# Eight stages of four transformer layers: semaphores cleared in three groups, one row read moved to the second Block

## The chip, the cores and the metric

The kernel runs on the 8 cores of one Trainium2 chip. Each core works on its own four of the 32 sequences and the cores never talk to each other. The metric is device time in microseconds of the slowest core. The median of three runs of the kernel before is 694.8 us (694.4 to 695.3).

## The reference

The input is x of 32 sequences, 256 tokens and 128 features, in fp32. Four layers follow each other, each of the form half a feed-forward, attention, half a feed-forward, all of them with a residual and a layer norm ahead:

```
x = x + 0.5 * ffn_l(layernorm(x))
x = x + attn_l(layernorm(x))
x = x + 0.5 * ffn_l(layernorm(x))        for l = 0, 1, 2, 3
```

- Layer 0: the feed-forward is one product with weights of +1 and -1, a scale, a bias and a clip at 100; the attention has 16 heads with relative positions.
- Layer 1: the feed-forward picks one of 8 experts by its score; the attention looks at a window of 16-token rows, mixes the heads with a 16 x 16 matrix and weighs the values.
- Layer 2: the feed-forward has a shared expert and the best 2 of 16 experts with gates; the attention has one head.
- Layer 3: the feed-forward is gated, 384 wide, with integer weights; the attention has 16 heads of 8 features with `elu + 1` features: the weight is the product of the rotated features divided by the product of the plain ones, a 256 x 256 quotient per head, then times the values.

## The kernel before, in words

**Stages.** `network` (lines 119 to 196) builds one straight program. Its twelve steps are joined into the eight stages of `STAGES`, numbered 1, 3, 4, 5, 6, 7, 10 and 11: attention 0 with the feed-forward ahead of it (1), feed-forward 1 clipped onto the end of layer 0's (3), attention 1 (4), feed-forward 1 again (5), the experts of layer 2 (6), attention 2 (7), attention 3 with two feed-forwards ahead of it (10), and the last feed-forward (11). Activations stay in SBUF, in `x_all`, from the first stage to the last. All of a core's four sequences go through a stage before the next one starts.

The stages allocate 79, 33, 34, 31, 27, 33, 83 and 12 of them, in the order of `STAGES` (counted in the code). `weight2` (256 bytes of each partition) is allocated at stage 3, as are the four tensors of `folds`, which are given up at stage 5.

**Attention 3** (`att3`, lines 2013 to 2681) is the one stage with two Blocks, one straight behind the other without a clear. The first (line 2241) works through the experts of layer 2 and the feed-forward ahead of the attention, and prepares the first sequences' features. The queries and keys are split into three bf16 parts and written to `parts_dram` in HBM (`write`, lines 2220 to 2223), then read back with the heads laid out as matmul operands (`read`, lines 2225 to 2239). A read is named by sequence `t`, by `kind` (0 for the plain features, of which the denominators are made, 1 for the rotated ones, of which the numerators are made) and by `half` of the heads; it is six `dma_start`s on SP, in turn for `q_rows` and `k_rows`:

```
for a in range(PARTS):
    ...
    sp.dma_start(q_rows[block_rows, kind, slots, :]...).then_inc(arrived, 16)
    sp.dma_start(k_rows[block_rows, kind, slots, :]...).then_inc(arrived, 16)
```

SP issues in order; a wait of one holds all behind it. In the first Block SP has a write and three reads of sequence 0: (kind 0, half 0), (kind 1, half 0), (kind 0, half 1). In the second Block (line 2454) it has the last read of sequence 0, then for each of the sequences 1 to 3 two writes, each waiting for POOL's `split`, and four reads. On TensorE, turn `p` of a sequence makes the numerators of heads 2p and 2p + 1, the denominators for turn p + 2 and the values of turn p - 2. `denominators` waits for the rows at p = 0 and p = 4, `numerators` likewise. The first Block ends with ScalarE's logarithms and exponentials of the first denominators (`inverses`, lines 2172 and 2176) and TensorE's first two pairs of denominators.

Of the kernel before, what the change touches and what calls it, by code (L numbers as in the profile page):

```python
# [18 lines left out]
P = 128  # L19
# [7 lines left out]

HEAD_ORDER = [4 * group + member for member in range(4) for group in range(4)]
STAGES = [1, 3, 4, 5, 6, 7, 10, 11]

HANDED = 4

# [86 lines left out]
def network(nc, ins, out):  # L119
    NB = ins["L0_attn_x"].shape[0]  # L120
    x_dram = ins["L0_attn_x"].rearrange("b (h p) d -> p (b h) d", p=P)
    out_dram = out.rearrange("b (h p) d -> p (b h) d", p=P)
    ctx = ExitStack()
    with ctx:
        def sb(name, shape, dt=F32):
            return ctx.enter_context(nc.sbuf_tensor(name, shape, dt))

        psum = ctx.enter_context(nc.psum_tensor("bank", [P, 8 * 512], F32))
        bank = [psum[:, 512 * i:512 * (i + 1)] for i in range(8)]
        x_all = sb("x_all", [P, NB * 2 * P])  # L130
        wt = sb("wt", [P, NWT, P])
        const = sb("const", [P, CONST_AT["pick_expert"][0]])
        bias_row = sb("bias_row", [P, NBIAS * P])
        ones_row = sb("ones_row", [1, P])
        col = sb("col", [P, 16])
        er_win = sb("er_win", [P, S])
        xn = sb("xn", [P, HANDED, P])
        power = sb("power", [P, HANDED])
        eps = sb("eps", [P, HANDED])
        scale_rows = sb("scale_rows", [P, P])  # L140
        bias_rows = sb("bias_rows", [P, P])
        mix = sb("mix", [P, HEADS, 8])
        wqkv1 = sb("wqkv1", [P, 3, 8, P])
        wout1 = sb("wout1", [P, 8, P])
        wg2 = sb("wg2", [P, 16, 64])
        wu2 = sb("wu2", [P, 16, 64])
        wd2 = sb("wd2", [P, 9, P])
        sgu2 = sb("sgu2", [P, 2, P])
        wr2 = sb("wr2", [P, 16])
        wqkv3 = sb("wqkv3", [P, 3 * P])  # L150
        wout3 = sb("wout3", [P, P])
        ffn_xT = sb("ffn_xT", [P, 2, 4 * P])
        chosen = sb("chosen", [P, 2, 4, 8])
        wT = sb("wT", [48, 2, 4 * P], BF16)
        pick = sb("pick", [48, 8 * P], BF16)
        parts = sb("parts", [P, 4, 8, 16])
        parts_dram = nc.dram_tensor("parts_dram", [NB, 2, 2, 3, DK, HEADS, S], BF16, kind="Internal").ap()
        g = dict(locals())

        def c(name):  # L160
            a, n = CONST_AT[name]
            return const[:, a:a + n]

        g["c"] = c
        stored, rest_loaded = Signal(nc, "stored"), Signal(nc, "rest_loaded")
        at = CONST_AT["pick_expert"][0]
        last_late = (ins["ffn3_w"], ins["const"][0:48, at:at + 8 * P])
        early, next_late, rest_late = loads(ins, g)

        stages = [ffn0, att0, ffn0, ffn1, att1, ffn1, ffn2, att2, ffn2, ffn3, att3, ffn3]  # L170
        names = ["ffn0_0_", "att0_1_", "ffn0_2_", "ffn1_3_", "att1_4_", "ffn1_5_", "ffn2_6_", "att2_7_", "ffn2_8_", "ffn3_9_", "att3_10_", "ffn3_11_"]
        opens = {1: Plain, 2: None, 4: Route1, 5: Route2, 7: Route2, 9: None, 10: Plain}
        for n in STAGES:
            g["hands_on"] = n != STAGES[-1]
            if n == 3:
                g["weight2"] = sb("weight2", [P, 4, 16])
                folds = ctx.enter_context(ExitStack())
                g["fold_qk"] = folds.enter_context(nc.sbuf_tensor("fold_qk", [P, HEADS, P], F32))
                g["fold_vo"] = folds.enter_context(nc.sbuf_tensor("fold_vo", [P, HEADS, P], F32))
                g["strips"] = folds.enter_context(nc.sbuf_tensor("strips", [P, 2, S // 16, ROOM], F32))  # L180
                g["strip_q"] = folds.enter_context(nc.sbuf_tensor("strip_q", [P, S // 8, HEADS, 8], F32))
            if n == 5:
                folds.close()
            g["opened"], g["opens"] = n - 1 in opens, opens.get(n)
            with nc.cleanup_on_exit():  # L185
                if n == 1:

                    att0(nc, g, NB, names[n], True, early, next_late, rest_late, rest_loaded, ins["att0_wqx"])
                elif n == 3:
                    ffn1(nc, g, NB, names[n], True, last_late, clipped=True)  # L190
                elif n == STAGES[-1]:
                    ffn3(nc, g, NB, names[n], True, (out_dram, stored))
                elif n == 5:
                    ffn1(nc, g, NB, names[n], True)
                else:
                    stages[n](nc, g, NB, names[n], True)

def loads(ins, g):

    wt, const, col, wd2 = g["wt"], g["const"], g["col"], g["wd2"]

    def consts(*names):
        a, z = CONST_AT[names[0]][0], sum(CONST_AT[names[-1]])
        return const[:, a:z], ins["const"][:, a:z]

    def turned(n, count, name):
        return wt[:, n:n + count, :], ins[name]

    early = [consts("ident"), turned(WF0, 1, "L0_ffn_weights"), (g["scale_rows"][:, :], ins["L0_ffn_scale"]), (g["bias_rows"][:, :], ins["L0_ffn_bias"])]  # L210
    next_late = [turned(WQ0, 4, "att0_w"), (g["er_win"][:, :], ins["L0_attn_Er"]),
                 (col[:, 0:15], ins["col"]), consts("head_of", "step8"), (g["bias_row"][:, :], ins["bias_row"])]
    rest_late = [consts("cos", "rank16"), turned(WE1, 8, "L1_ffn_expert_w"), (wt[:, GW1, 0:8], ins["L1_ffn_gate_w"]),
            (g["wqkv1"][:, :, :, :], ins["L1_attn_w_qkv"]), (g["mix"][:, :, :], ins["L1_attn_w_th"]), consts("window"),
            (g["wout1"][:, :, :], ins["L1_attn_w_out"].rearrange("(t p) d -> p t d", p=P)),
            (g["wg2"][:, :, :], ins["L2_ffn_Wg"]), (g["wu2"][:, :, :], ins["L2_ffn_Wu"]),
            (wd2[:, :, :], ins["L2_ffn_Wd"]), (g["sgu2"][:, :, :], ins["L2_ffn_Sgu"]), (g["wr2"][:, :], ins["L2_ffn_Wr"]),
            turned(WQ2, 3, "L2_attn_W_qkv"),
            (g["wqkv3"][:, :], ins["L3_attn_w_qkv"]), (g["wout3"][:, :], ins["L3_attn_w_out"])]
    return early, next_late, rest_late  # L220
# [1792 lines left out]
def att3(nc, g, NB, pre, handed):  # L2013
# [4 lines left out]
    with ExitStack() as ctx:  # L2018
        sb = lambda name, shape, dt=F32: ctx.enter_context(nc.sbuf_tensor(name, shape, dt))
# [205 lines left out]
        def read(sp, t, kind, half):  # L2225
            slots = slice(half * PAIRS, (half + 1) * PAIRS)
            arrived = rows_in[kind][half].sem
            sp.wait_ge(written[kind].sem, written[kind].at(t + 1, 0))

            if t >= 1:  # L2230
                sp.wait_ge(num_ps.sem, num_ps.at(t - 1, (half + 1) * PAIRS // 2))

            for a in range(PARTS):
                block_rows = slice(a * PARTS * DK, (a + 1) * PARTS * DK)
                sp.dma_start(q_rows[block_rows, kind, slots, :].rearrange("r h i -> r (h i)"),
                             store[t, kind, 0, a, :, slots, :].rearrange("d h i -> d (h i)").unsqueeze(1).broadcast_to([DK, PARTS, PAIRS * S])).then_inc(arrived, 16)
                sp.dma_start(k_rows[block_rows, kind, slots, :].rearrange("r h i -> r (h i)"),
                             store[t, kind, 1, :, :, slots, :].rearrange("b d h i -> d b (h i)")).then_inc(arrived, 16)

        with nc.Block() as block:
# [86 lines left out]
            @block.sync  # L2328
            def _(sp):
                write(sp, 0, 0)  # L2330
                read(sp, 0, 0, 0)
                read(sp, 0, 1, 0)
                read(sp, 0, 0, 1)

            @block.scalar
            def _(act):
# [117 lines left out]
        with nc.Block() as block:  # L2454
# [99 lines left out]
            @block.sync  # L2554
            def _(sp):

                read(sp, 0, 1, 1)
                for t in range(1, NB):
                    for kind in range(2):
                        write(sp, t, kind)  # L2560
                    for half in range(2):
                        for kind in range(2):
                            read(sp, t, kind, half)
# [498 lines left out]
```

## Time and profile before

| | us |
|---|---|
| median of 3 runs (lowest, highest) | 694.8 (694.4, 695.3) |
| the profiled execution, its own time | 692.74 |
| its span, slowest core (6) | 690.1 |
| its spans on the other cores | 686.6 to 689.3 |
| TensorE busy, share of the span | 591.3, 86% |
| VectorE busy | 442.4, 64% |
| ScalarE busy | 294.1, 43% |
| POOL busy | 234.4, 34% |

The busy times are those of the page, which is of a core with a span of 689.1 us; all rows below are of core 6 unless they name another. The profile is of one execution; its times count from the first instruction of a core's program. Busy time leaves out what an engine's sequencer does: waits, drains, clears and the issue of DMAs. These stand in the rows with a q behind the engine (POOLq, SPq). PEld is TensorE's load of weights, which overlaps the matmuls.

### The profile page before, as it was taken

What the parts mean: (1) busy time and instruction counts of PE and PEld (TensorE: products, weight loads), DVE (VectorE), ACT (ScalarE), POOL (GpSimd) and SP (SyncE); (2) the same over time, 40 slices, a digit from 0 to 9 for tenths busy, and PEclk for the clock granted to TensorE, in tenths of its full rate; (3) what the DMA queues carried; (4) which work ended last, traced back from release to release, by engine and by line L of the source; (5) the groups of instructions that cost most, each with busy time, mean ns of one, the idle gap of its engine ahead of it and who ended that gap; (6) DMA issues with size and microseconds to landing.
All of it is one profiled execution on the core that took longest, in us unless ns stands there. A gap on an engine that the chain in (4) does not pass through costs nothing. (4 is left out here: it accounts for less than half of the span.)

```text
span 689.1 us, 13635 instructions; the slowest of 8 cores (686.6 to 690.1 us)
## 1 busy us (share of the span) xinstructions
PE 591.3 (86%) x5336; PEld 408.6 (59%) x5336; DVE 442.4 (64%) x1040; ACT 294.1 (43%) x614; POOL 234.4 (34%) x206
## 2 busy tenths in 40 slices
PE   3799999979978999989499987699996698989887
PEld 2676767648767877878355555455553353544444
DVE  6686657736564443636867735666754789788965
ACT  1276766604344335320222333133243584756531
POOL 2323752001021111201323421133236488786640
PEclk9899999968999999999889999699998798999999
DMA  6800120010000000000000000000002332234101
GB/s 203 268 3 20 53 70 3 2 46 2 0 3 2 1 2 2 2 2 1 0 1 0 1 0 0 2 1 0 1 1 80 116 101 94 93 92 119 44 1 30
DMA packets 17374, 25.22 MB, mean 37 GB/s; under 512 B 1904, under 2 KB 13040, under 8 KB 17184
## 3 DMA queue, kind: packets, MB, share of 16 engines
q1 hardware_dynamic: 15472, 23.45, 11.2%
q10 hardware_dynamic: 1840, 0.92, 0.5%
q8 instruction: 42, 0.69, 0.4%
q14 instruction: 20, 0.16, 0.1%
HBM read 20.43 MB, written 3.93 MB: 35 GB/s over the span
## 5 line engine op out<-in xcount | busy, mean ns | idle before, releaser
L2529 POOL TENSOR_TENSOR att_w_fix<-att_miss,att_w 128x512 f32<-128x512 f32 x48 | 65.7, 1383 | 29.2 <-DVE att_w L2486 29.2
L1615 DVE TENSOR_REDUCE att_low<-bank 128x4 f32<-128x1024 f32 x32 | 39.1, 1223 | 29.9 <-PE bank L1884 29.7
L1792 ACT ACTIVATE att_prob<-bank,att_low 128x256 f32<-128x256 f32 x128 | 50.2, 476 | 14.3 <-DVE att_low L1615 11.4
L2205 PE MATMUL bank<-att_q_rows,att_k_rows 72*128 72x256 bf16 x256 | 40.4, 290 | 16.1 <-DVE att_miss L2475 9.7
L2807 POOL TENSOR_TENSOR att_moved<-att_masked,att_low 128x392 f32<-128x392 f32 x16 | 13.5, 842 | 101.9 <-DVE att_low L2738 101.9
L2205 PEld LDWEIGHTS bank<-att_q_rows,att_k_rows 72*128 72x128 bf16 x256 | 22.3, 101 | 37.9 <-issue 14.1
L1878 PE MATMUL bank<-att_k,att_q_heads 64*64 64x256 f32 x512 | 40.2, 389 | 1.4 <-DVE att_q_steps L1573 0.7
L2172 ACT ACTIVATE att_inv<-bank 128x512 f32<-128x512 f32 x64 | 34.8, 598 | 14.2 <-PE bank L2205 14.2
L2343 ACT ACTIVATE att_th<-bank 128x512 f32<-128x512 f32 x24 | 14.3, 597 | 60.4 <-PE bank L2414 53.2
L783 PE MATMUL bank<-wt,ffn_xT 128*128 128x128 f32 x256 | 34.8, 296 | 3.5 <-PEq L185 3.5
L2176 ACT ACTIVATE att_inv<-att_inv 128x512 f32<-128x512 f32 x64 | 37.0, 636 | 0.0
L2628 PE MATMUL bank<-att_w,att_v 128*32 128x256 f32 x256 | 36.3, 408 | 0.8 <-ACT att_oT L2569 0.8
L1898 PE MATMUL bank<-const,att_prob 128*128 128x128 f32 x256 | 36.0, 284 | 1.0 <-DVE att_probT L1609 1.0
L783 PEld LDWEIGHTS bank<-wt,ffn_xT 128*128 128x128 f32 x256 | 32.9, 209 | 4.4 <-issue 4.0
L2628 PE MATMUL bank<-att_w_fix,att_v 128*32 128x256 f32 x192 | 34.3, 388 | 0.9 <-POOL att_w_fix L2529 0.9
L2475 DVE SCALAR_TENSOR_TENSOR att_miss<-bank,att_inv 128x512 f32<-128x512 f32 x48 | 31.3, 680 | 5.2 <-ACT att_inv L2176 5.2
L2947 PE MATMUL bank<-fold_vo,att_aT 128*128 128x128 f32 x256 | 32.0, 286 | 2.4 <-ACT att_aT L2841 0.9
L2250 DVE SCALAR_TENSOR_TENSOR att_hid<-att_th,bank 128x512 f32<-128x512 f32 x24 | 16.4, 683 | 26.3 <-ACT att_th L2343 26.3
L2947 PEld LDWEIGHTS bank<-fold_vo,att_aT 128*128 128x128 f32 x256 | 30.7, 201 | 4.3 <-issue 3.0
L2309 POOL TENSOR_TENSOR att_hid<-att_hid,att_share 128x512 f32<-128x512 f32 x16 | 20.4, 1274 | 37.1 <-DVE att_hid L2252 37.0
L1898 PEld LDWEIGHTS bank<-const,att_prob 128*128 128x128 f32 x256 | 28.3, 144 | 6.2 <-issue 2.6
L801 PE MATMUL bank<-strips,fold_qk 128*128 128x256 f32 x128 | 31.6, 396 | 0.3 <-ACT strip_q L807 0.3
(417 smaller groups left out, 1379.4 us busy)
## 6 DMA issues: line engine op xcount, KB each, us to landing
att_q_rows<-parts_dram SPq DMA_DIRECT2D x48, 96.0 KB
att_k_rows<-parts_dram SPq DMA_DIRECT2D x48, 96.0 KB
parts_dram<-att_parts SPq DMA_DIRECT2D x7, 384.0 KB, 2.6
att_q_again<-att_q_dram SPq DMA_DIRECT2D x8, 256.0 KB
wqkv<-in_L_attn_w_qkv_dram SPq DMA_DIRECT2D x1, 1536.0 KB, 10.3
const<-in_const_dram SPq DMA_DIRECT2D x1, 588.0 KB, 4.0
wd<-in_L_ffn_Wd_dram SPq DMA_DIRECT2D x1, 576.0 KB, 7.7
ffn_raw_int<-in_ffn_w_dram SPq DMA_DIRECT2D x1, 576.0 KB, 3.8
```

The source lines that it names most:

```text
L783: last = pe.matmul(bank[:, k * P:(k + 1) * P], g["ffn_xT"][:, t, k * P:(k + 1) * P], g["wt"][:, WE1 + e, :], start=True, stop=True)
L801: last = pe.matmul(dst[:, m * S:(m + 1) * S], g["fold_qk"][:, 2 * w + m, :], g["strips"][:, t % 2, :, KEYS - 16:KEYS], start=True, stop=True)
L1615: dve.tensor_reduce(low[:, u % 2, :], unit_b[u % 2].rearrange("p half two c -> p (half two) c"), AX.X, ALU.max, negate=True).then_inc(low_ ...
L1792: last = act.activation(prob[:, u % 2, two, half, :], unit_b[u % 2][:, half, two, :], ACT.Exp, bias=low[:, u % 2, 2 * half + two:2 * half ...
L1878: pe.matmul(unit_b[u % 2][cols, half, two, :], q_heads[rows, t % 2, 4 * u + 2 * two + m, :, :].rearrange("p h i -> p (h i)"), k[rows, t % ...
L1898: last = pe.transpose(flip_b[two][:, (2 * j + half) * P:(2 * j + half + 1) * P], prob[:, u % 2, two, half, j * P:(j + 1) * P], c("ident"))
L2172: act.activation(inv[:, n % 4, :], den_b[n % DEN][:, :], ACT.Ln).then_inc(logged.sem, 1)
L2176: act.activation(inv[:, n % 4, :], inv[:, n % 4, :], ACT.Exp, scale=-1.0).then_inc(inverted.sem, 1)
L2205: last = pe.matmul(banks[e][:, j * S:(j + 1) * S], k_rows[:, kind, 2 * p + e, j * P:(j + 1) * P], q_rows[:, kind, 2 * p + e, :], start=Tru ...
L2529: pool.tensor_tensor(flat(w_fix[:, place % 4]), miss[:, n % 4, :], flat(w[:, n % 6]), ALU.mult).then_inc(w_pool.sem, 1)
L2628: last = pe.matmul(o_b[32 * grp:32 * grp + 32, 0:S], v[:, t % 2, j, at:at + 32], src, start=(m == 0 and j == 0 and term == 0), stop=(m == ...
L2947: last = pe.matmul(out_ps[:, k * P:(k + 1) * P], aT[:, h, k * P:(k + 1) * P], g["fold_vo"][:, h, :], start=(h == 0), stop=(h == H - 1))
```

## The change

- `CLEARED = (1, 5, 10)` names the stages ahead of which a new clean-up begins. The stages 1, 3 and 4 share one, 5, 6 and 7 the second, 10 and 11 the third. Semaphores of a group have numbers of their own and are cleared together, at the end of stages 4, 7 and 11. Between 1 and 3, 3 and 4, 5 and 6, 6 and 7, and 10 and 11 only the barrier at the end of the Block is left.
- `weight2` is allocated ahead of the first stage, so that the clean-up does not take it back; `folds` is a stack of its own and closed ahead of the clean-up at stage 5.
- SP's read of sequence 0, kind 0, half 1 moves from the end of the first Block of `att3` to the start of the second.

```diff
 STAGES = [1, 3, 4, 5, 6, 7, 10, 11]
+CLEARED = (1, 5, 10)
...
+        g["weight2"] = sb("weight2", [P, 4, 16])
+        together = ExitStack()
         for n in STAGES:
             g["hands_on"] = n != STAGES[-1]
+            if n == 5:
+                folds.close()
+            if n in CLEARED:
+                together.close()
+                together.enter_context(nc.cleanup_on_exit())
             if n == 3:
-                g["weight2"] = sb("weight2", [P, 4, 16])
-                folds = ctx.enter_context(ExitStack())
+                folds = ExitStack()
...
-            if n == 5:
-                folds.close()
             g["opened"], g["opens"] = n - 1 in opens, opens.get(n)
-            with nc.cleanup_on_exit():
-                if n == 1:
+            if n == 1:
...
+        together.close()
...
                 write(sp, 0, 0)
                 read(sp, 0, 0, 0)
                 read(sp, 0, 1, 0)
-                read(sp, 0, 0, 1)
...
             @block.sync
             def _(sp):
 
+                read(sp, 0, 0, 1)
                 read(sp, 0, 1, 1)
```

## Rows read from the trace of the kernel before

**Rows 1.** The page, part 1 (busy us, share, instructions), and the view of the cores.

```profile
core 6: 690.1 us, clock 0.936
...
PE 591.3 (86%) x5336; PEld 408.6 (59%) x5336; DVE 442.4 (64%) x1040; ACT 294.1 (43%) x614; POOL 234.4 (34%) x206
```

**Rows 2.** Line 185, all of it: count, ns min/median/max, first and last start.

```profile
L185 POOLq EVENT_SEMAPHORE_RANGE_CLEAR  x8: 92/218/481, 151.3 to 689.7; - x8
```

**Rows 3.** Timeline around five crossings: start us, duration us, instruction, [idle before, its releaser].

```profile
150.41 0.42 DVE L1603 TENSOR_TENSOR x_all<-bank,x_all 128x256 f32<-128x256 f32 x1 [1.70 <-PE bank L1937]
...
152.45 1.84 PE L783 MATMUL bank<-wt,ffn_xT 128*128 128x128 f32 x7 [2.08 <-PEq L185]
...
188.60 0.59 ACT L807 COPY strip_q<-bank 128x512 f32<-128x512 f32 x1 [0.32 <-PE bank L801]
...
190.12 0.90 PE L2904 MATMUL bank<-strips,strip_q 128*32 128x49 f32 x64 [1.55 <-PEq L185]
...
342.53 0.22 DVE L577 TENSOR_TENSOR parts<-ffn_open_left,ffn_open_rounded 128x64 f32<-128x64 f32 x1
...
343.67 1.09 PE L583 MATMUL bank<-const,parts 128*128 128x128 f32 x4 [8.78 <-PEq L185]
...
407.07 0.69 DVE L1101 TENSOR_TENSOR x_all<-bank,x_all 128x512 f32<-128x512 f32 x1 [1.25 <-PE bank L1177]
...
408.66 0.41 PE L368 MATMUL bank<-const,xn 128*128 128x128 f32 x2 [1.62 <-PEq L185]
...
667.11 0.42 DVE L2461 TENSOR_TENSOR x_all<-bank,x_all 128x256 f32<-128x256 f32 x1 [4.37 <-PE bank L2641]
...
668.80 1.10 PE L1302 MATMUL bank<-ffn_xT,wt 128*128 128x512 f32 x2 [1.73 <-PEq L185]
```

**Rows 4.** Timeline of SP alone, 530 to 560 us.

```profile
538.15 0.65 SPq L2238 DMA_DIRECT2D att_k_rows<-parts_dram  x1
538.84 0.65 SPq L2236 DMA_DIRECT2D att_q_rows<-parts_dram  x1
...
542.28 0.65 SPq L2238 DMA_DIRECT2D att_k_rows<-parts_dram  x1
543.67 0.65 SPq L2236 DMA_DIRECT2D att_q_rows<-parts_dram  x1
...
550.49 8.26 SPq L2222 DMA_DIRECT2D parts_dram<-att_parts  x2
```

**Rows 5.** Line 2241, the first Block of attention 3: its barrier's drains.

```profile
L2241 ACTq DRAIN  x1: 1032/1032/1032, 541.3 to 541.3; - x1
L2241 SPq DRAIN  x1: 464/464/464, 543.0 to 543.0; - x1
```

**Rows 6.** Timeline of all engines, 536 to 560 us.

```profile
541.12 1.15 ACT L2176 ACTIVATE att_inv<-att_inv 128x512 f32<-128x512 f32 x2
...
543.71 0.60 PE L2205 MATMUL bank<-att_q_rows,att_k_rows 72*128 72x256 bf16 x4 [2.27 <-PEq L2241]
...
549.30 1.16 POOL L2115 TENSOR_TENSOR att_parts<-att_left,att_parts 128x512 bf16<-128x512 f32 x1
...
555.04 0.61 PE L2205 MATMUL bank<-att_q_rows,att_k_rows 72*128 72x256 bf16 x4
...
559.40 0.60 PE L2205 MATMUL bank<-att_q_rows,att_k_rows 72*128 72x256 bf16 x4
```

**Rows 7.** Timeline around the crossing from stage 7 to 10.

```profile
443.32 0.23 DVE L577 TENSOR_TENSOR parts<-att_open_left,att_open_rounded 128x64 f32<-128x64 f32 x1
...
444.79 0.67 PE L583 MATMUL bank<-const,parts 128*128 128x128 f32 x4 [2.30 <-PEq L185]
```

**Rows 8.** Windows of core 6: stretch, us, busy of PE, PEld, DVE, ACT, POOL, clock, DMA.

```profile
541.50:544.20 2.70, 0.49 (x4) 0.32 (x4) 0.73 (x2) 1.29 (x3) 0.32 (x1) 1.00 0.43 137
544.30:554.40 10.10, 6.53 (x27) 2.82 (x27) 10.00 (x22) 4.80 (x11) 7.14 (x6) 0.50 0.35 109
```

**Rows 9.** Windows: the second Block of attention 3 on core 6, then core 2.

```profile
543.66:667.69 124.03, 106.67 (x744) 55.85 (x744) 106.95 (x190) 77.31 (x152) 91.61 (x72) 0.92 0.27 84
...
543.09:664.15 121.06, 103.69 (x744) 54.73 (x744) 106.79 (x190) 77.32 (x152) 91.53 (x72) 0.94 0.29 86
```

More of the change, by code:

```diff
@@ L181, in network @@
                 g["strip_q"] = folds.enter_context(nc.sbuf_tensor("strip_q", [P, S // 8, HEADS, 8], F32))
-            if n == 5:
-                folds.close()
             g["opened"], g["opens"] = n - 1 in opens, opens.get(n)
-            with nc.cleanup_on_exit():
-                if n == 1:
[L188 to L196, printed above, removed]
+            if n == 1:
+                att0(nc, g, NB, names[n], True, early, next_late, rest_late, rest_loaded, ins["att0_wqx"])
+            elif n == 3:
+                ffn1(nc, g, NB, names[n], True, last_late, clipped=True)
+            elif n == STAGES[-1]:
+                ffn3(nc, g, NB, names[n], True, (out_dram, stored))
+            elif n == 5:
+                ffn1(nc, g, NB, names[n], True)
+            else:
+                stages[n](nc, g, NB, names[n], True)
+        together.close()
 def loads(ins, g):
```

## The prediction

> **What bounds the kernel now.** I read the page and the view of the cores first. The slowest core's span is 690.1 us, TensorE is busy for 86% and VectorE for 64% [rows 1]; no engine is full, so what counts is what the stages wait for. A stage ends in a barrier of all engines, so the total is a plain sum of stages, and what is saved between two stages is saved at the end, unless the next stage's own waits take it back. Then I asked for everything recorded on line 185, the `with nc.cleanup_on_exit()`: eight clears on POOL, 92 to 481 ns each [rows 2], each followed by a second all-engine barrier. The engines are idle there. To price a crossing to 10 ns I used the timeline: the end of the last instruction of the old stage, and the start of the new stage's first matmuls, whose wait the rows put down to line 185 [rows 3].
>
> **What a crossing costs.** Each row gives start and duration, so the last operation's end is their sum.
> - Stage 1 to 3: 150.41 + 0.42 = 150.83, next matmul 152.45: 1.62 us.
> - 3 to 4: 188.60 + 0.59 = 189.19 to 190.12: 0.93 us.
> - 5 to 6: 342.53 + 0.22 = 342.75 to 343.67: 0.92 us.
> - 6 to 7: 407.07 + 0.69 = 407.76 to 408.66: 0.90 us.
> - 10 to 11: 667.11 + 0.42 = 667.53 to 668.80: 1.27 us.
>
> Together 5.64 us. What remains of a crossing when clear and second barrier go is seen inside stage 10, which has two Blocks and nothing between them. There SP comes last: its last issue ends at 542.28 + 0.65 = 542.93 [rows 4], its drain takes 0.46 us [rows 5], and the first matmul is at 543.71 [rows 6]: 543.71 - 543.39 = 0.32 us. That is the nearest row for the new form, so I keep 0.32 us of each of the five crossings. **Removed: 5.64 - 5 x 0.32 = 4.04 us.** All of it is on the path: in each of the five TensorE, which carries the next stage, waits for line 185 and for nothing else.
>
> **What comes back.** The clears are moved, not dropped. The stages own 79, 33, 34, 31, 27, 33, 83 and 12 semaphores; the clear after stage 4 grows from 34 to 146, that after 7 from 33 to 91, that at the end from 12 to 95: 253 more in all. The price of one is the difference between two crossings: with 27 semaphores (6 to 7) 0.90 us, with 83 (10 to 11) 1.27 us, so 0.37 / 56 = 6.6 ns. The instruction alone, 92 ns for 12 and 481 ns for 83 [rows 2], gives 5.5 ns. I take 6.6 ns, which holds the longer drain ahead of the clear as well: **253 x 6.6 ns = +1.67 us**. No row has a clear of over 83, so 146 is extrapolated. Bounds: 1.4 us by the instruction alone, and twice 1.67 if a large clear is worse than linear.
>
> **A pause on POOL.** Two crossings are longer than their clears explain. From 7 to 10 (33 semaphores) it is 443.32 + 0.23 = 443.55 to 444.79, 1.24 us [rows 7], where 5 to 6 (31 semaphores) has 0.92: 0.32 us more. From 1 to 3 (79) it is 0.35 us more than 10 to 11 (83). The pause at 1 to 3 is within the 4.04 us. The one at 7 to 10 is at a crossing that stays. I take these pauses to hang on places in POOL's own instruction stream; four crossings ahead of this place lose five POOL instructions each (two drains, a clear, two semaphore steps), so the place moves 20 instructions further, into stage 10, where POOL waits for others anyway. I count **-0.32 us**; the bound above is 0, if it stays. The Trainium skill, in Runtime: NRT & Kernel Launch, section Instruction fetch mechanics, has the instructions of an engine arrive in blocks, fetched ahead in sequence, with a crossing mostly hidden. Entirely hidden would make this term 0 and the forecast 0.3 us higher; the 0.32 us above is not hidden.
>
> **The moved read.** `read` issues six DMAs on SP, 0.69 us apart. In the first Block SP issues three reads and is the last engine at the barrier: its drain ends at 542.93 + 0.46 = 543.39. The next is ScalarE, whose two exponentials end at 541.12 + 1.15 = 542.27 [rows 6] with a drain that ends with them [rows 5]. Without the last read SP is done at about 538.8 + 0.5 = 539.3, so ScalarE decides: **543.39 - 542.27 = -1.12 us**. Bounds: 0 if the second Block soon waits for something that does not come sooner, 1.25 if the drain hides less.
> What the six issues cost behind the barrier: SP now issues two reads there, 12 x 0.69 = 8.3 us from 542.6, so until 550.9 on the old clock. Denominators of heads 8 and on need the moved read; they start at 555.04 [rows 6], 1.12 us earlier from now on, at 553.9. Its last issue is then at 546.1; the read before the barrier was last issued at 538.15 and used at 543.71, so 5.6 us is enough for a landing, and it is there by 551.7. Numerators of heads 8 and on start at 559.40, new 558.3, and need the other read: last issue 550.2, there by 555.8. Queued behind both is the write of the second sequence's features, issued at 550.49 when POOL's split ends at 549.30 + 1.16 = 550.46; it goes out at 550.9, 0.4 us later than before and 1.5 later than it could. The following write ends at 550.49 + 8.26 = 558.75 and lasts about 0.4, so it waits for POOL until 558.4 [rows 4], and no read of the second sequence is issued ahead of that one. So the cover is this second write: its cost is nothing. If it went, 0.4 to 1.5 us would show. Placing `weight2` earlier and closing `folds` elsewhere add no instruction.
>
> **Sum.** -4.04 + 1.67 - 0.32 - 1.12 = -3.8 us. The profiled execution took 692.7 us (span 690.1 and 2.6 around it): it would take 688.9. The median of the runs shown, 694.8, lies 2.1 above the profiled one, so the forecast is 691.0 us. A measurement here can tell about 0.2%, 1.4 us, from no change.
>
> **Rivals.**
> - **TensorE's clock.** It is granted in two levels. After the boundary in stage 10, with TensorE busy for 0.49 of 2.70 us, it stood at 0.50 (1.2 GHz) from 544.3 to 554.4 [rows 8]. The same Block took core 6 124.03 us at a mean of 0.92 and core 2 121.06 at 0.94 [rows 9]: a step of 0.02 costs 3.0 us. Shorter idle speaks for more clock, while every stage now begins elsewhere against whatever the chip looks at. One step better in the slowest core gives 688.0, one worse 694.0. **The slower side** is the same mechanism in this Block: if its rows, and so its matmuls, bunch differently and two steps are lost, 691.0 + 6.0 = 697.0. It decides from 3.8 + 1.4 = 5.2 us lost, nearly two steps; against it speaks that no core of this execution shows it. The Trainium skill, in TensorE: Matmul & The Clock Gate, section on the two states, has the low clock as the default and activity as what lifts it; the 0.49 of 2.70 us ahead of the fall agrees, and by that rule shorter gaps can only help.
> - **Starts exposed.** Barrier and clear may have covered the arrival of the next stage's instructions. If each of the five crossings shows one pause of 0.35 us, 691.0 + 1.7 = 692.7. For it: two pauses are seen. Against: TensorE and SP start at once after the Blocks' boundary in stage 10. The skill's page on the runtime, same section, is the rule behind it.
> - **The read brings nothing**, because the second Block's rows or splits hold it: 692.1.
> - **It does not do what it says:** the stages' first waits take up the time, or the large clears cost all of it: 694.8. Against: the wait ahead of the first matmul is put down to line 185 in all five crossings [rows 3].
>
> **How the numbers follow.** Forecast 691.0: 0.50. Read without effect 692.1: 0.08. Starts exposed 692.7: 0.08. Clock one step better 688.0: 0.12, one worse 694.0: 0.13, two worse 697.0: 0.05. No effect 694.8: 0.04. Faster by over 0.2% means under 693.4: 0.50 + 0.08 + 0.08 + 0.12 = 0.78. Within: 0.13 + 0.04 = 0.17. Slower: 0.05. The range 688.4 to 694.2 leaves out half of the better clock, the two-step loss, no effect and a tail of the one-step loss, 0.18; it takes in the doubled clear (692.7), the pause that stays (691.3) and a read worth nothing.
>
> **What the profile after would show.** Three clears in place of eight, near 0.83, 0.53 and 0.55 us (5.5 ns each more from 92 ns for 12); five crossings of 0.32 us; the crossings that stay longer by about 0.74, 0.38 and 0.55 us, with 7 to 10 shorter by 0.32 if the pause has moved. In stage 10 ScalarE's drain last at the Blocks' barrier, twelve row reads behind it, no wait of TensorE for them, and the second write bound by POOL. I am wrong if a crossing without a clear takes much over 0.32 us, if the clear of 146 is far over 1 us, if TensorE waits for the moved rows, or if the clock's low stretches of the slowest core change by more than the sum.

## The result, and the profile after

The changed kernel takes 685.6 us, the median of four runs (685.4 to 685.8), beside 694.6 us for the kernel before (four runs, 691.0 to 695.3). The ratio is 0.9882, with a 95% interval of 0.9863 to 0.9902. Forecast were 691.0 us, with 688.4 as the lower end. The gain is 9 us where 3.8 were forecast: the sign was right, and the size lies outside the range. The ratios are of executions in which neither die's clock was held below the other's, but in the first four experiments, and in the kernel before that they are compared with, some of these still have two or more cores at a mean clock near 0.90 (697 to 703 us), which widens their intervals.

The profiled execution took 685.39 us (692.74 before). The view of the cores and the first part of its page:

```profile
core 0: 683.6 us, clock 0.936
...
core 6: 681.5 us, clock 0.939
...
PE 588.2 (86%) x5336; PEld 405.2 (59%) x5336; DVE 442.5 (65%) x1040; ACT 294.1 (43%) x614; POOL 234.7 (34%) x206
```

The two pages are of different cores (a span of 689.1 us before, core 0 after); on core 6 alone TensorE is busy for 592.2 us before and 588.7 after. The same 5336 matmuls are busy for 3.1 to 3.4 us less, while the other engines' times have not moved. Nothing in the edit touches a matmul. That is the first sign that part of the gain is TensorE's clock.

Since stages end in barriers, the total can be taken apart from one release of a barrier to the next. Core 6, the slowest of before, gives this table. The times were worked out from the trace's records of TensorE's waits at the barriers. "10a" and "10b" are the first and second Block of attention 3. A crossing is the time added between the release of the stage's own barrier and the start of the next stage.

| core 6, us | before | after | difference |
|---|---|---|---|
| five crossings without a clear now | 1.29, 0.63, 0.60, 0.57, 0.95 | 0 each | -4.04 |
| crossing 4 to 5, 7 to 10, and the end | 0.63, 0.93, 0.48 | 1.40, 1.02, 1.05 | +1.43 |
| 10a | 98.92 | 97.93 | -0.99 |
| stage 3 | 37.05 | 34.45 | -2.60 |
| stage 4 | 124.82 | 125.49 | +0.67 |
| 10b | 124.14 | 121.64 | -2.50 |
| stages 1, 5, 6, 7, 11 | 151.05, 27.50, 64.41, 35.21, 20.89 | 150.62, 27.81, 64.06, 35.00, 20.94 | -0.63 |
| sum | 690.1 | 681.5 | -8.6 |

The first three rows are what the prediction priced: -3.6 us, where its sum was -3.8. The other 5.0 us are in work that the edit does not touch.

The table is of one core, and that core gained the most. The slowest core of before had a span of 690.1 us (core 6), the slowest of after has 683.6 (core 0), which is 6.5 us less; the mean over the eight cores fell by 6.4 us, from 688.4 to 681.9. The profiled executions differ by 7.4 us and the medians by 9.0.

**Crossings and clears.** Timeline of core 6 of the changed kernel around four crossings (start us, duration us, instruction, [idle before, its releaser]):

```profile
149.97 0.42 DVE L1608 TENSOR_TENSOR x_all<-bank,x_all 128x256 f32<-128x256 f32 x1 [1.70 <-PE bank L1942]
...
150.72 2.05 PE L788 MATMUL bank<-wt,ffn_xT 128*128 128x128 f32 x8 [0.79 <-PEq L1569]
...
184.28 0.58 ACT L812 COPY strip_q<-bank 128x512 f32<-128x512 f32 x1 [0.32 <-PE bank L806]
...
185.17 0.90 PE L2909 MATMUL bank<-strips,strip_q 128*32 128x49 f32 x64 [0.93 <-PEq L852]
...
309.92 0.42 DVE L2771 TENSOR_TENSOR x_all<-bank,x_all 128x256 f32<-128x256 f32 x1 [9.09 <-PE bank L2952]
...
312.07 3.14 PE L788 MATMUL bank<-wt,ffn_xT 128*128 128x128 f32 x26 [2.19 <-PEq L181]
...
658.78 0.42 DVE L2465 TENSOR_TENSOR x_all<-bank,x_all 128x256 f32<-128x256 f32 x1 [4.37 <-PE bank L2646]
...
659.52 1.10 PE L1307 MATMUL bank<-ffn_xT,wt 128*128 128x512 f32 x2 [0.78 <-PEq L2458]
```

Without a clear, 150.72 - 150.39 = 0.33 us (1.62 in [rows 3]), 185.17 - 184.86 = 0.31 (0.93), 659.52 - 659.20 = 0.32 (1.27). The releaser is now the Block itself (L1569, L852, L2458), not the clean-up line. The crossing from 4 to 5 keeps its clear and takes 312.07 - 310.34 = 1.73 us. The clears on POOL, one line of the view for each of the two places that issue them:

```profile
L181 POOLq EVENT_SEMAPHORE_RANGE_CLEAR  x2: 524/676/829, 311.6 to 441.2; - x2
...
L201 POOLq EVENT_SEMAPHORE_RANGE_CLEAR  x1: 546/546/546, 682.7 to 682.7; - x1
```

They take 829 ns for 146 semaphores, 524 for 91 and 546 for 95, where 0.83, 0.53 and 0.55 us were forecast from [rows 2]. The clear is linear up to 146.

**The moved read.** The drains at the barrier of 10a's Block, then the timeline of core 6 behind it:

```profile
L2246 SPq DRAIN  x1: 497/497/497, 533.7 to 533.7; - x1
...
L2246 ACTq DRAIN  x1: 1032/1032/1032, 536.6 to 536.6; - x1
```

```profile
536.42 1.15 ACT L2181 ACTIVATE att_inv<-att_inv 128x512 f32<-128x512 f32 x2
537.84 0.65 SPq L2241 DMA_DIRECT2D att_q_rows<-parts_dram  x1
...
537.88 0.60 PE L2210 MATMUL bank<-att_q_rows,att_k_rows 72*128 72x256 bf16 x4 [1.13 <-PEq L2246]
...
543.47 1.15 POOL L2120 TENSOR_TENSOR att_parts<-att_left,att_parts 128x512 bf16<-128x512 f32 x1
543.96 1.03 PE L2210 MATMUL bank<-att_q_rows,att_k_rows 72*128 72x256 bf16 x4 [2.51 <-DVE att_miss L2479]
...
545.82 0.65 SPq L2243 DMA_DIRECT2D att_k_rows<-parts_dram  x1
546.51 6.40 SPq L2227 DMA_DIRECT2D parts_dram<-att_parts  x2
...
549.68 0.74 PE L2210 MATMUL bank<-att_q_rows,att_k_rows 72*128 72x256 bf16 x4
...
551.36 1.16 POOL L2120 TENSOR_TENSOR att_parts<-att_left,att_parts 128x512 bf16<-128x512 f32 x1
```

SP is done at 533.7 + 0.5 = 534.2. ScalarE ends last, at 536.42 + 1.15 = 537.57, and TensorE starts 0.31 us behind it. Twelve issues follow, from 537.84 to 546.47, and the first write goes out at 546.51, 1.9 us after POOL's split has ended at 544.62. The second write ends at 552.91, behind POOL's next split, which ends at 552.52: it is bound by POOL. TensorE's denominators at 549.68 wait for nothing; the 2.51 us wait at 543.96 is for VectorE and stood at 549.79 of before with the same length.

**The clock.** Windows of core 6 in stage 3, of before and then of after (stretch, us, busy of PE, PEld, DVE, ACT, POOL, granted clock, DMA share, GB/s):

```profile
152.40:158.50 6.10, 6.05 (x34) 5.41 (x34) 2.31 (x11) 1.09 (x2) 3.23 (x3) 0.50 0.44 133
158.50:172.20 13.70, 12.93 (x123) 11.52 (x123) 11.05 (x29) 5.58 (x10) 1.01 (x1) 1.00 0.00 0
172.20:175.60 3.40, 3.40 (x18) 3.40 (x18) 3.06 (x18) 1.46 (x2) 1.01 (x1) 0.50 0.02 5
```

```profile
150.65:154.00 3.35, 3.28 (x20) 3.08 (x22) 2.31 (x11) 0.00 (x0) 1.51 (x3) 0.50 0.68 205
154.00:185.10 31.10, 29.37 (x234) 25.44 (x232) 21.16 (x58) 13.85 (x27) 3.73 (x3) 1.00 0.02 5
```

Windows of core 6 in 10b after, the low stretch and then the whole Block, to be laid beside [rows 8] and [rows 9]:

```profile
539.70:549.90 10.20, 6.95 (x28) 2.70 (x27) 10.10 (x22) 4.90 (x11) 7.30 (x7) 0.50 0.48 146
537.85:659.45 121.60, 105.51 (x744) 55.11 (x744) 106.78 (x190) 77.25 (x152) 91.58 (x72) 0.93 0.29 88
```

Stage 3 of before opens with 6.1 us at 1.2 GHz and has another 3.4 us of it from 172.2; after, it has 3.4 us at its start and none later. That is some 6.2 us less at the low level and 2.60 us less time, 0.42 us per us. In 10b the low level stands for 20.5 us before and 17.1 us after. Its low stretch began 0.6 us after the Block did (544.2, the Block from 543.61) and now begins 1.9 us after it (539.7, the Block from 537.77). Stage 4 paid a part back: it holds 3.4 us more of the low level now, and took 0.67 us longer. The amount alone does not decide: on core 2 stage 4 has 6.8 us at the low level before and after, and took 124.77 us before and 126.24 after.

In stage 3 and in 10b the pattern is the same on the other cores. Stage 3 took 36.8 to 37.1 us on all eight before and 34.3 to 34.7 after. 10b before fell into two groups, 121.2 to 121.4 on cores 0, 1, 2 and 4 and 123.9 to 124.1 on cores 3, 5, 6 and 7; after, it is 121.6 to 121.7 on all eight. In the longer group the low stretch begins 0.34 to 0.64 us after the Block, in the shorter one 0.91 to 1.32. After the change it begins 1.95 to 2.03 us after the Block on every core, though the Block itself begins anywhere from 537.4 to 539.9 us. So the place of the low stretch is not drawn anew on each core. The slowest core is now core 0, because a low stretch fell into its stage 5, which took 29.13 us (27.8 on the others), after a stage 1 of 151.96 us.

### The profile page after: what moved, and what is told of

Its sections match the earlier page's. It is cut to its first block and busy times, and to the rows that moved or that the text cites. A ratio compares the mean times of both kernels' runs of the same rounds, so it can differ in the third digit from the quotient of the medians.

```text
span 683.6 us, 13570 instructions; the slowest of 8 cores (681.0 to 683.6 us)
## 1 busy us (share of the span) xinstructions
PE 588.2 (86%) x5336; PEld 405.2 (59%) x5336; DVE 442.5 (65%) x1040; ACT 294.1 (43%) x614; POOL 234.7 (34%) x206
## 5 line engine op out<-in xcount | busy, mean ns | idle before, releaser
L2210 PE MATMUL bank<-att_q_rows,att_k_rows 72*128 72x256 bf16 x256 | 38.7, 282 | 13.7 <-DVE att_miss L2479 8.2
L2177 ACT ACTIVATE att_inv<-bank 128x512 f32<-128x512 f32 x64 | 34.8, 598 | 12.5 <-PE bank L2210 12.5
L2952 PE MATMUL bank<-fold_vo,att_aT 128*128 128x128 f32 x256 | 30.3, 277 | 2.7 <-issue 1.1
L2952 PEld LDWEIGHTS bank<-fold_vo,att_aT 128*128 128x128 f32 x256 | 29.1, 192 | 4.6 <-issue 3.3
```

What stands on the lines that cost most here:

```text
L2177: act.activation(inv[:, n % 4, :], den_b[n % DEN][:, :], ACT.Ln).then_inc(logged.sem, 1)
L2210: last = pe.matmul(banks[e][:, j * S:(j + 1) * S], k_rows[:, kind, 2 * p + e, j * P:(j + 1) * P], q_rows[:, kind, 2 * p + e, :], start=Tru ...
L2952: last = pe.matmul(out_ps[:, k * P:(k + 1) * P], aT[:, h, k * P:(k + 1) * P], g["fold_vo"][:, h, :], start=(h == 0), stop=(h == H - 1))
```

## The experiments

The theory after the result: barriers, clears, pause and read are worth what the sum said, and the rest is where the stages begin against TensorE's low stretches. The rival: the empty crossing itself makes the next stage begin at the low clock, so that a crossing without a clear is worth 2.6 us more in stage 3 whatever the time at which it comes.

**The read alone.** The kernel before, with only the read moved:

```diff
                 read(sp, 0, 1, 0)
-                read(sp, 0, 0, 1)
...
             def _(sp):
+                read(sp, 0, 0, 1)
                 read(sp, 0, 1, 1)
```

> The kernel before with the row read moved and nothing else. Theory (barrier arithmetic plus TensorE's clock, whose low stretches depend on where a stage begins): the first Block of attention 3 becomes 0.9 to 1.1 us shorter (98.9 to 97.9), and the second, which starts 1 us earlier against the clock, loses its slow pattern: 121.2 to 121.8 on every core in place of 123.9 on four of them, so 3.3 to 3.6 us less in a run that had the slow pattern. All stages ahead of it are unchanged (stage 3 at 36.8 to 37.1 us). Rival (the 2.5 us in the second Block come with the groups): 1.0 us less, second Block still up to 124.

Ratio 0.9938 (0.9893 to 0.9983); the medians are 691.4 and 694.4 us, 3.0 less where 3.3 to 3.6 were forecast. 10a took 97.8 to 97.9 us on all cores, 0.5 to 1.2 less than before. 10b took 121.63 to 121.77 us on six cores (cores 6 and 7, with a granted clock of 0.81 in part of it, took 129.5); none of the six was in the group of 124. So the edit of one line also puts 10b into the shorter group. Stage 3 stayed at 36.8 to 37.2 us, but for core 0. There stage 1 had ended 3 to 5 us earlier than on the others, and with the clear still in the crossing stage 3 took 34.86 us:

```profile
148.40:153.10 4.70, 4.65 (x27) 4.23 (x28) 2.31 (x11) 0.54 (x2) 2.88 (x3) 0.50 0.55 172
153.10:183.20 30.10, 28.51 (x225) 24.79 (x224) 21.16 (x58) 13.31 (x27) 2.35 (x3) 1.00 0.00 1
```

These are windows of core 0: 4.7 us at the low level, then full clock to the end. A short stage 3 doesn't need a crossing without a clear.

**The groups alone.** The changed kernel, with the read back in the first Block:

```diff
                 read(sp, 0, 1, 0)
+                read(sp, 0, 0, 1)
...
             def _(sp):
-                read(sp, 0, 0, 1)
                 read(sp, 0, 1, 1)
```

> The changed kernel with the row read back in the first Block. Theory: five crossings gone and three clears longer, together -2.6 us; stage 3 at 34.3 to 34.7 us in place of 37.0, stage 4 longer by 0.7 to 1.4; first Block of attention 3 at 98.4 to 99.0; the second Block either 121.2 or 124, by where it begins against the clock. In all -3.5 to -7 us. Rival (stage 3's gain needs more than an earlier start on TensorE): stage 3 at 37.0.

Ratio 0.9883 (0.981 to 0.9955). The interval is too wide to tell it from the changed kernel; the stage times tell more. Stage 3 took 34.3 to 34.5 us on all cores. Two sizes missed: stage 4 was longer on seven cores, 125.7 to 126.2 us, but took 123.2 on core 3, which had no low level in it; and 10a took 98.0 to 99.7. Without the moved read 10b came in two groups again: 121.2 to 121.6 on five cores, 123.9 to 124.1 on cores 1, 4 and 5. The two parts of the change thus each brought one of the two gains of clock.

**The first group alone.** Stages 1, 3 and 4 share a clear, the others keep their own, and the read is back in the first Block:

```diff
-CLEARED = (1, 5, 10)
+CLEARED = (1, 5, 6, 7, 10, 11)
```

> Only stages 1, 3 and 4 share a clear; all else as before. Theory: crossings 1 to 3 and 3 to 4 lose 1.29 and 0.63 us, the clear after stage 4 gains 0.77, stage 3 becomes 2.4 us shorter by clock (34.3 to 34.7), stage 4 0.7 to 1.4 us longer: -2.2 to -2.9 us up to the end of stage 4, and what the second Block of attention 3 makes of it (0 to -2.7) behind. Rival (stage 3's gain comes of the whole change): stage 3 at 37.0, -1.15 us up to the end of stage 4.

Ratio 0.9935 (0.9854 to 1.0016). The crossing from 4 to 5 took 1.40 us, as in the changed kernel. Stage 3 took 34.3 to 34.7 us on six cores, and 37.02 on cores 3 and 4, whose stage 1 had ended at 147.4 and 146.9. Windows of core 3:

```profile
147.45:153.40 5.95, 5.87 (x32) 5.34 (x32) 2.31 (x11) 1.08 (x2) 3.22 (x3) 0.50 0.46 136
153.40:167.10 13.70, 12.93 (x122) 11.39 (x121) 10.90 (x29) 5.44 (x10) 1.01 (x1) 1.00 0.00 0
167.10:170.50 3.40, 3.40 (x17) 3.40 (x18) 3.06 (x18) 1.59 (x3) 1.01 (x1) 0.50 0.02 5
```

This is the pattern of before, 5.95 us of low level and 3.4 more after another 13.7, without any clear in the crossing. Together with core 0 of the run with the read alone, both sides are seen: with a clear and short, without one and long. The rival falls.

**TensorE busy in the crossing.** The kernel before, with seven matmuls of 128 columns on TensorE between stage 1 and its clear. They compute nothing that is used:

```diff
                     att0(nc, g, NB, names[n], True, early, next_late, rest_late, rest_loaded, ins["att0_wqx"])
+                    for k in range(7):
+                        nc.tensor.matmul(g["bank"][EXPERT_BANKS[0]][:, 0:P], g["ffn_xT"][:, 0, 0:P], g["wt"][:, WE1, :], start=True, stop=True)
```

> The kernel before with seven matmuls of 128 columns, whose result is not used, on TensorE between the end of stage 1's Block and the clear's barrier. Barriers and clears are all as before; the crossing may grow by up to 0.2 us. Theory (clock): TensorE is busy ahead of stage 3, the low stretch after the crossing is 3.4 us in place of 6.8 as in the changed kernel, and stage 3 takes 34.3 to 35.5 us in place of 37.0. Rival (stage 3 is shorter because its loads, first reads or instructions come earlier against its work): stage 3 stays at 36.8 to 37.1.

Ratio 1.0017 (0.9952 to 1.0081). The expectation on the crossing missed: it took 3.2 to 3.6 us in place of 1.29, since the seven matmuls ran as fourteen passes at the low level. Timeline of core 6:

```profile
149.41 0.42 DVE L1605 TENSOR_TENSOR x_all<-bank,x_all 128x256 f32<-128x256 f32 x1 [1.71 <-PE bank L1939]
...
150.16 3.32 PE L190 MATMUL bank<-wt,ffn_xT 128*128 128x128 f32 x14 [0.79 <-PEq L1566]
...
153.79 1.13 PE L785 MATMUL bank<-wt,ffn_xT 128*128 128x128 f32 x8 [0.31 <-PEq L185]
```

Stage 3 began at full clock here (eight passes in 1.13 us, where the changed kernel's took 2.05) and took 34.4 to 34.8 us on seven cores. On core 0, whose stage 1 had ended at 147.11, it took 36.93, though TensorE had been as busy in the crossing. The start had moved by 2 us as well, so this run does not separate a busy TensorE from another start. Core 0 speaks for the start.

**Waits put back at stage 3.** The changed kernel, with four bare barriers in place of the clear's crossing:

```diff
             g["hands_on"] = n != STAGES[-1]
+            if n == 3:
+                for k in range(4):
+                    nc.all_engine_barrier()
```

> The changed kernel with four barriers of all engines and no clear between stages 1 and 3, about 1.3 us in all, as long as what the change took away there. Theory (stage 3's time hangs on where it begins against TensorE's clock): stage 3 takes 36.8 to 37.2 us again in place of 34.3 to 34.7, with 9 to 10 us of it at the low clock in place of 3.4 to 4.1; the crossing costs 1.3; stage 4 is back at 124.8; together +2.5 to +4 us against the changed kernel up to the end of stage 4. Rival (stage 3's 2.5 us came of the clear or of semaphore numbers): stage 3 stays at 34.5, +1.3 us.

There is no ratio for it; its profiled execution took 689.8 us, 4.4 more than that of the changed kernel. Stage 3 went back to 36.8 to 37.0 us on six cores, with 9.1 to 9.6 us at the low level, and was 35.1 on cores 2 and 7, with 5.2 us. Two sizes missed. Four barriers took 1.71 us and not 1.3, since the second took 0.7 us where the other three took 0.33. In it POOL began its drain 0.40 us after its last semaphore step, which is 0.06 in the others, and the drain itself took 178 ns in place of 34 to 41 (line L180 below). By the count of the instructions in the trace this is POOL's 65th, and the pause of the kernel before at the crossing from 1 to 3 (0.38 us) stands ahead of its 65th as well. And stage 4 did not go back to 124.8, but took 125.4 to 126.3.

```profile
L180 POOLq DRAIN  x4: 34/38/178, 150.3 to 151.7; - x4
```

**Waits within stage 10.** The changed kernel with four, and with two, bare barriers between 10a and 10b:

```diff
+        for k in range(4):
+            nc.all_engine_barrier()
         with nc.Block() as block:
```

> The changed kernel with four barriers of all engines between the two Blocks of attention 3, about 1.3 us. Theory (the second Block's time hangs on how far its start is from the next low stretch of TensorE's clock): in all traces so far the slow pattern of 123.9 to 124.2 us goes with a low stretch that begins 0.33 to 0.83 us after the start, and 121.2 to 121.7 with 0.9 to 2.0; the changed kernel has 1.9 to 2.0, so with 1.3 us less it is 0.6 and the second Block takes 123.9 to 124.2 on nearly all cores: +1.3 +2.4 = +3.7 us. Rival (the slow pattern came of the row reads' order on SP): second Block at 121.7, +1.3 us.

> As the run with four barriers, with two, about 0.65 us. Theory: the low stretch begins 1.3 us after the start, the second Block takes 121.2 to 121.5 on all cores, 0.3 less than in the changed kernel, so +0.3 us in all. Rival (row reads): 121.7, +0.65 us.

Four barriers (1.7 us): ratio 0.9953 (0.9929 to 0.9977), and 10b took 123.86 to 123.94 us on seven cores, as forecast (core 1, with 27.3 us at the low level, took 127.3). Two barriers (1.03 us): no ratio, the profiled execution took 686.2 us and one more 688.9; 10b took 121.08 to 121.13 us on seven cores and 124.16 on core 2, where all eight had been forecast short. In both runs the second barrier took 0.7 us, the others 0.33. Windows from the start of 10b, core 3 of the run with four and then core 6 of the run with two:

```profile
541.15:541.50 0.35, 0.26 (x3) 0.27 (x4) 0.26 (x1) 0.29 (x1) 0.00 (x0) 1.00 0.00 0
541.50:551.70 10.20, 6.81 (x30) 2.78 (x28) 10.10 (x21) 4.91 (x11) 7.14 (x6) 0.50 0.45 135
541.15:665.05 123.90, 106.67 (x744) 55.79 (x744) 106.87 (x190) 77.32 (x152) 91.57 (x72) 0.92 0.29 87
```

```profile
538.75:539.60 0.85, 0.60 (x4) 0.32 (x4) 0.75 (x2) 0.78 (x2) 0.00 (x0) 1.00 0.04 10
539.60:549.80 10.20, 6.78 (x27) 2.96 (x28) 10.10 (x21) 4.91 (x10) 7.14 (x6) 0.50 0.48 140
538.75:659.85 121.10, 103.67 (x744) 54.72 (x744) 106.75 (x190) 77.32 (x152) 91.63 (x72) 0.94 0.29 89
```

This pair is the plainest reading of the study. With two barriers the low stretch begins where it began without them (539.6 and 539.7): the Block has moved towards it, not it with the Block. One us more of idle time made the Block 0.5 us shorter, the next 0.7 us made it 2.8 us longer. VectorE's, ScalarE's and POOL's busy times are equal in both to 0.2 us; only TensorE's differ.

**Clears beside the work.** A version with no clear on the path. Each stage's semaphores are cleared by POOL alone behind the stage's barrier, with no second barrier, and their numbers are held back for one stage, so that nobody uses them while the clear runs. The read is moved as in the change:

```diff
-                together.close()
-                together.enter_context(nc.cleanup_on_exit())
...
+            own = list(nc.allocated_since(before_stage))
+            for h in held:
+                nc.release_semaphore(h)
+            nc.clear_and_free_semaphores(own)
+            if n == STAGES[-1]:
+                nc.all_engine_barrier()
+            else:
+                held = [nc.alloc_semaphore(name=f"held{n}_{i}", num=i) for i in own]
```

> The changed kernel, but every stage's semaphores are cleared by POOL alone right behind the stage's Block, with no barrier after it; the next stage has other numbers, and only the one after the next gets these again, behind one more Block's barrier. Seven crossings at 0.05 to 0.1 us of sequencer time beside the Block's barrier, and the end with a clear of 12 as in the kernel before (0.48). Theory: -1.40 -1.02 -0.57 = -3.0 us against the changed kernel, less up to 0.5 us where POOL comes late after a clear of 79 or 83, and up to 3 us either way by where the stages now begin against the clock. Rival (the clears hide the arrival of the next stage's instructions): less than 1 us gained.

Ratio 0.9824 (0.9806 to 0.9843), with cores at 676.8 to 680.3 us. Every crossing is as short as one without a clear; 0.48 us is left at the end. POOL still clears, in ten pieces of up to 464 ns, and nobody waits for it:

```profile
L201 POOLq EVENT_SEMAPHORE_RANGE_CLEAR  x10: 88/198/464, 150.4 to 678.3; - x10
```

The three kept crossings cost the changed kernel 1.40 + 1.02 + 1.05 = 3.47 us, of which this takes 2.99. The same dependence on the start stands here as well: stage 7 took 33.7 or 36.1 us, 10b 121.3 to 121.7 (123.9 on core 7).

**Both again on one chip.** The changed kernel and the version above, beside each other:

> The changed kernel once more, on the same chip as the next run. Theory: stage 3 at 34.3 to 34.8, second Block of attention 3 at 121.6 to 121.8 on all cores, crossings 1.40 and 1.02 us where a clear is left, 1.05 at the end; ratio to the kernel before 0.986 to 0.990.

> The kernel with the clears aside once more: no clear between the stages on the path, 0.48 us at the end. Theory: 3.0 us less than the changed kernel of the run beside it by the barriers alone, 2 to 4.5 with what the clock adds or takes; ratio to the kernel before 0.980 to 0.985. Rival (the gain was the chip's or the clock's): within 1 us of the changed kernel.

The changed kernel: ratio 0.9897 (0.9876 to 0.9918), with stage 3 at 34.3 to 34.75 us, 10b at 121.64 to 121.71 and crossings of 1.40, 1.02 and 1.05 us as in its first profile. Stage 11 took 22.5 us on every core, 1.5 more than in the first profile: the granted clock was 0.81 in most of it (on core 0 from 665.1 to 682.6 us), a value that is neither of the two levels. The clears aside: ratio 0.9836 (0.9818 to 0.9855), intervals that do not meet. It is faster than both kernels, by some 4 us against the changed one. The barriers account for 3.0 of these; in its profile four cores, not eight, had the longer stage 11. On its core 7 stage 1 ended at 146.81 and stage 3 took 37.03 us, again without a clear in the crossing.

**All cores together.** The twelve profiles have 86 cores with an undisturbed 10b, which means that the core was not held at a lower clock in or ahead of it. Ordered by the time from the Block's start to the start of the next low stretch (worked out from the clock's records in the traces):

| low stretch begins after, us | cores | 10b takes, us | at the low level, us |
|---|---|---|---|
| 0.08 to 0.13 | 3 | 122.4 to 122.5 | 20.5 to 23.9 |
| 0.27 to 0.91 | 16 | 123.9 to 124.2 | 20.5 |
| 0.90 to 1.45 | 25 | 121.1 to 121.5 | 13.7 |
| 1.58 to 2.08 | 37 | 121.6 to 121.8 | 13.7 or 17.1 |
| 3.86 to 4.07 | 4 | 123.9 to 124.1 | 17.1 |
| no low stretch near the start | 1 | 122.3 | 23.5 |

Only at 0.90 to 0.91 us do two groups meet. The groups at 1.58 to 2.08 and at 3.86 to 4.07 us again show that the amount at the low level does not decide alone: 17.1 us of it go with 121.7 and with 123.9. For stage 3 there are 90 such cores: 62 with 3.4 to 4.7 us at the low level take 34.3 to 34.9 us, two with 5.2 take 35.1, and 26 with 9.0 to 10.0 take 36.8 to 37.2. Eight of the 62 have the clear in the crossing, and four of the 26 have neither a clear nor a barrier there.

## Why the prediction was wrong

**What bounds the kernel** held: the stages add up, and every saved crossing arrived at the end.

**The crossings** held: -4.04 us forecast, -4.04 measured, each crossing without a clear at 0.31 to 0.33 us.

**The clears** held: the instructions took the forecast times to the hundredth of a us. The crossings that keep one grew by 0.77, 0.09 and 0.57 us, where 0.74, 0.06 (0.38 less the pause of 0.32) and 0.55 were forecast. The doubled price was not needed.

**The pause on POOL** held as far as it was seen: it is gone from the crossing 7 to 10. A pause of 0.37 us came back in the second of the barriers put in at stage 3, on every core, ahead of the same POOL instruction by count as at the crossing from 1 to 3 of before; in the changed kernel this instruction lies within stage 3. That supports the place in POOL's own stream. A pause of the same size stands in the second barrier between 10a and 10b. The Trainium skill, in Runtime: NRT & Kernel Launch, section Instruction fetch mechanics, has the fetch mostly hidden; by that rule the term would have been 0. The 0.37 us shows in full, but no run shows what POOL does in it.

**The moved read** held in time and in mechanism: -0.99 us on core 6 where -1.12 was forecast, ScalarE last at the barrier, no wait for rows, and the second write bound by POOL. The read without effect and the starts exposed, two of the rivals, are excluded: the one by 10a, the other by the five crossings of 0.31 to 0.33 us.

**The term of the clock failed.** The sum had it at 0, and the rival had it as one step of 3.0 us for the better (0.12) or the worse (0.13), in 10b alone. On core 6 it measured -2.50 us in 10b, -2.60 in stage 3 and +0.67 in stage 4, -4.4 together. The size of one step, 3.0 forecast, was near; three things about it were not.
- It was looked for in one Block only. Stage 3 of before shows 0.50 in its first 6.1 us and again at 172.2, as plainly as 10b shows it in [rows 8], and all eight cores had it. One step in each place gives 691.0 - 2.50 - 2.60 = 685.9. That this is within 0.3 us of the measured time is partly luck: the steps are core 6's, stage 4 is left out, and a second term was off, as said below.
- It was taken as chance around zero. The low stretch had the same place in 10b on all eight cores after the change (1.95 to 2.03 us). And [rows 9] already held two groups of one Block, and the slowest core was in the worse of them. For the slowest of eight cores with four in the worse group, a new start could hardly cost and could well gain: better and worse should not have had equal chances.
- The range reached 2.6 us below the forecast, and the two steps together are 5.1. Two steps for the worse were given a chance, two for the better none.

**The 2.1 us between the profiled execution and the median failed too.** The prediction carried them over from the kernel before (692.7 and 694.8). After the change they are 685.58 - 685.39 = 0.2 us. Of the 5.4 us by which 691.0 was too high, 3.5 are in the profiled execution (688.9 forecast, 685.4 measured), where the clock's term is, and 1.9 are in this term. What the other executions of the kernel before lost is not traced. The experiments show one loss of such a size: on 28 of their cores stage 11 took 22.4 to 22.6 us in place of 20.9, with a granted clock of 0.81 in it.

The prediction quoted a rule, from the Trainium skill's page TensorE: Matmul & The Clock Gate, section on the two states, by which shorter gaps can only help. The sum of this change agrees with it. The run with two barriers does not: one us more of idle time ahead of 10b and the Block was 0.5 us shorter. The same section of the Trainium skill has the clock's steps running free of the kernel, so that the outcome depends on where among them the work begins. With that the table of 86 cores agrees, and it is the half of the section that the forecast should have weighed.

**What stays open.** Why a start 0.3 to 0.9 us ahead of a low stretch leads to 6.8 us more of the low level than one at 0.9 to 1.4 us was not tried; the runs show only that it does. The small differences of stages 1, 5, 6, 7 and 11, -0.63 us together, were not traced, beyond the low stretch in core 0's stage 5. For the same reason it isn't settled that the whole gain of 4.4 us belongs to the edit on any other input or with any further edit ahead of stage 3. It came again on a second chip, where the low stretch began 1.92 to 2.06 us after 10b did.

## What to carry to other kernels

Before costing an edit that shortens the path, lay the granted clock of every stage of every core beside its time: where one stage falls into two groups among the cores, the edit will move each core from one to the other, and the range has to hold that step once for each such stage, in the direction in which the slowest core can move. A clear of semaphores costs its instruction and a second barrier of all engines on the path; it can be put off to fewer places, or taken off the path by holding the numbers back for a stage. After an edit of this kind, compare stage times core by core, from release to release: a total cannot tell a barrier removed from a low stretch avoided.

## What the runs showed of the hardware

- A stage of 37 us and one of 124 us each took 2.5 us more or less with the same instructions, by where they began against TensorE's low stretches. A us at the low level cost 0.42 us in stage 3. Where in a stage it falls counts as well: stage 4 took 124.8 and 126.2 us with the same 6.8 us of it.
- Idle time can help: 1.03 us of added barriers made the Block behind them 0.5 us shorter, and left the whole execution at 686.2 us beside 685.4.
- A bare barrier of all five engines, all of them waiting, takes 0.33 us. A clear of a range of semaphores took 88 ns to 829 ns, 5.5 ns for each semaphore (92 for 12, 481 for 83, 829 for 146).
- Seven fp32 matmuls of 128 columns on an idle TensorE took 3.3 us, 0.24 us for each of fourteen passes, where eight such passes took 1.13 us at full clock directly behind them.
- One barrier of a row of four took 0.7 us and not 0.33, the second, at the same place of POOL's instructions on every core.
- A granted clock of 0.81 in most of stage 11 made it 22.4 to 22.6 us long in place of 20.9.
